# Attention on one core: scores over 32 rows, maxima of two heads at once, causal mask on VectorE and Pool

## The diff under test

- Score and maximum matmuls take 32 rows of `k_st` and `q_st`/`q_less`, the row group of the head; `k_one`, its zeros and its DMA are gone.
- The maxima of two heads go into one pair of PSUM banks. In layer 2 one `tensor_reduce` takes both; in layer 3 one `tensor_tensor_reduce` for each head adds the mask and takes the maximum. They are no longer negated: `subtract` subtracts them.
- In layer 3 both mask matmuls are gone; Pool's `affine_select` zeroes the masked part of the diagonal tile of `probs`, once a slot for four heads.
- PSUM: four banks for maxima (two before), two for scores (four before).
- In layer 3 the PV of a slot runs two slots later (one before); `probs` has a tile for each `kt`.
- In layer 3 the mean over a head is taken off the weights once, ahead, in place of off q and k in each batch; Pool's jobs for the heads are moved between its selects.
- Within a slot the order of the jobs is changed.

```diff
-        k_one = [sb(f"k_one{g}", [P, H4, N], F32R) for g in range(G)]
-        maxima = pair("maxima", [P, T, P])
-        probs = [sb(f"probs{i}", [P, N]) for i in range(2 * H4)]
+        maxima = pair("maxima", [P, T, H4, 32])
+        probs = [sb(f"probs{i}", [P, H4, N]) for i in range(T)]
...
-        best = Ring(sem, "best", bank[0:2], UNITS)
-        score = Ring(sem, "score", bank[2:6], G * T * H4)
+        best = Ring(sem, "best", [best_scores[:, 0:2, :], best_scores[:, 2:4, :]], PAIRS)
+        score = Ring(sem, "score", bank[0:2], G * T * H4)
...
             def maximum(ub, ug, n):                                   # TensorE
-                last = pe.matmul(bank[:, 0:keys(qt)], q_st[ug][:, qt * P:(qt + 1) * P], k_one[ug][:, h, 0:keys(qt)],
-                                 start=True, stop=not causal)
-                if causal:
-                    last = pe.matmul(bank[:, qt * P:(qt + 1) * P], ident16[:, :], after_q[:, :], start=False, stop=True)
+                for i, h in enumerate((h0, h1)):
+                    last = pe.matmul(bank[:, i, 0:keys(qt)], q_st[ug][32 * h:32 * h + 32, qt * P:(qt + 1) * P],
+                                     k_st[ug][32 * h:32 * h + 32, 0:keys(qt)], start=True, stop=True)
...
             def scores(b, par, g, kt, h):
-                last = pe.matmul(bank[:, rows(kt)], k_one[g][:, h, kt * P:(kt + 1) * P], q_less[g % 2][:, rows(kt)],
-                                 start=True, stop=not causal)
-                if causal:
-                    last = pe.matmul(bank[:, kt * P:(kt + 1) * P], ident16[:, :], after_k[:, :], start=False, stop=True)
-                last.then_inc(score.full, 1)
+                pe.matmul(bank[:, rows(kt)], k_st[g][32 * h:32 * h + 32, kt * P:(kt + 1) * P],
+                          q_less[g % 2][32 * h:32 * h + 32, rows(kt)], start=True, stop=True).then_inc(score.full, 1)
...
             def values(b, par, g, kt):
+                if causal:
+                    pe.wait_ge(past_only, (b * G + g) * T + (kt + 1))
+                pe.wait_ge(score.free, score.drained(b, n + H4 - 1))
...
-                        score_and_maximum(0)                          # TensorE, one slot
-                        score_and_maximum(1)
...
-                        score_and_maximum(2)
-                        score_and_maximum(3)
+                        if unit:
+                            maximum(*unit[0])
+                        scores(b, par, g, kt, 0)
+                        scores(b, par, g, kt, 1)
...
+                        if unit:
+                            maximum(*unit[1])
+                        scores(b, par, g, kt, 2)
+                        scores(b, par, g, kt, 3)
+                        if finished := valued(kind, b, par, g, kt):
+                            values(*finished)
...
             def maximum(ub, ug, n):                                   # VectorE
-                dve.tensor_reduce(maxima[ug % 2][:, qt, row:row + 1], bank[:, 0:keys(qt)], AX_X, ALU.max, negate=True)\
-                   .then_inc(best.free, 1)
+                if causal:
+                    dve.sem_inc(pair_seen, 1)
+                    for i, h in enumerate((h0, h1)):
+                        last = dve.tensor_tensor_reduce(
+                            bank[:, i, 0:keys(qt)], bank[:, i, 0:keys(qt)], after_q[:, N - keys(qt):N], 1.0, MASKED,
+                            ALU.add, ALU.max, maxima[ug % 2][:, qt, h, ROW_MAX:ROW_MAX + 1])
+                else:
+                    last = dve.tensor_reduce(maxima[ug % 2][:, qt, h0:h1 + 1, ROW_MAX], bank, AX_X, ALU.max)
+                last.then_inc(best.free, 1)
...
+            def keep_past(b, par, g, kt):                             # Pool
+                n = (g * T + kt) * H4
+                diagonal = probs[kt][:, :, kt * P:(kt + 1) * P]
+                pool.wait_ge(score.free, score.drained(b, n + H4 - 1))
+                pool.sem_inc(probs_seen, 1)
+                pool.affine_select(out=diagonal, in_=diagonal, compare_op=ALU.is_ge, fill=0.0, base=0,
+                                   pattern=[[0, H4], [1, P]], channel_multiplier=-1).then_inc(past_only, 1)
...
+                for g in range(G):                                    # Pool, layer 3
+                    for kt in range(T):
+                        keep_past(b, par, g, kt)
+                        if kind == "first" and (g, kt) == (0, 0):
+                            scale_heads(pool, norm, 1)
+                        if more and (g, kt) == (1, 0):
+                            head(b + 2, par)
+                        if more and (g, kt) == SQUARE_AT:
+                            square(kind, b, 0, b + 2)
+                        if more and (g, kt) == VAR_AT:
+                            scale_heads(pool, norm, b + 2)
```

More of the change, by code:

```diff
@@ L1000, in attention @@
     G, H4 = 4, 4
-    UNITS = T * H4
-    HALF = UNITS // 2
+    PAIRS = T * H4 // 2
+    HALF = PAIRS // 2
+    LAG = 2 if causal else 1
     ROW_MAX = 3 * HD
@@ L1021, in part @@
         for g in range(G):
+            late = more or later(g, 3)[0] == 0
             for kt in range(T):
[L1023 to L1032, removed]
+                whole = [JOB_AT[g, kt]] if more and (g, kt) in JOB_AT else []
+                if kt == 0:
+                    names += whole + ([("QS", g)] if late else [])
+                if kt == 1 and late:
+                    names.append(("KS", g))
+                if kt == LAG and not (kind == "first" and g == 0):
+                    names.append(("OT", g))
+                if kt == LAG + 1 and (more or later(g, 1)[0] == 0):
                     names.append(("MT", g))
+                if kt == 3:
+                    names += whole
         return names
@@ L1064, in attention @@
+            after_q = sb("after_q", [P, N])
         else:
             w_qk = pair("w_qk", [P, P])
-        bank = banks(8)
-        best = Ring(sem, "best", bank[0:2], UNITS)
-        score = Ring(sem, "score", bank[2:6], G * T * H4)
[L1069 to L1073, removed]
+        best_scores = ctx.enter_context(nc.psum_tensor(f"a{layer}_best_scores", [P, 4, N], F32))
@@ new lines, in attention @@
+        bank = banks(4)
+        best = Ring(sem, "best", [best_scores[:, 0:2, :], best_scores[:, 2:4, :]], PAIRS)
+        score = Ring(sem, "score", bank[0:2], G * T * H4)
+        pv = bank[2]
+        misc = Misc(sem, "misc", bank[3], pv, lists, (("QS", 0), ("MT", 0), ("QS", 2)))
+        pv_round, pv_free, hi_ready, k_ones_ready, select_zero, select_ready, v_zero, v_ones, dve_setup, dve_own = (
+            sem(n) for n in ("pv_round", "pv_free", "hi_ready", "k_ones_ready", "select_zero", "select_ready",
@@ L1074, in attention @@
                              "v_zero", "v_ones", "dve_setup", "dve_own"))
         if causal:
-            mask_zero, masks, silu_ready, gated, heads_done, mean_ready, sq_ready, ln_var, log_ready, rstd_ready, dve_ln, \
-                heads_ln = (sem(n) for n in ("mask_zero", "masks", "silu_ready", "gated", "heads_done", "mean_ready", "sq_ready",
-                                            "ln_var", "log_ready", "rstd_ready", "dve_ln", "heads_ln"))
+            mask_zero, mask_ready, silu_ready, gated, heads_done, sq_ready, ln_var, log_ready, rstd_ready, dve_ln, \
+                heads_ln, w_centred, past_only, pair_seen, probs_seen = (sem(n) for n in (
+                    "mask_zero", "mask_ready", "silu_ready", "gated", "heads_done", "sq_ready", "ln_var", "log_ready",
+                    "rstd_ready", "dve_ln", "heads_ln", "w_centred", "past_only", "pair_seen",
+                    "probs_seen"))
@@ L1106, in units, with heads_of @@
                 return []
-            first = (HALF, HALF + H4, 0, H4)[kt]
-            return [(b + db, ug, n) for n in range(first, first + H4)]
+            first = (HALF, HALF + 2, 0, 2)[kt]
+            return [(b + db, ug, n) for n in (first, first + 1)]
+        def heads_of(n):
+            return (QUERY_TILES[n // 2],) + ((2, 3) if n % 2 == 0 else (0, 1))
         def stacked(kind, b, g):
@@ L1115, in unit_count, with valued, square_heads @@
         def unit_count(b, g):
-            return (b * G + g) * UNITS
-        def groups(t):
-            return t[:, :, :, :].rearrange("p t h d -> p (t h) d")
+            return (b * G + g) * PAIRS
+        def valued(kind, b, par, g, kt):
+            g, kt, back = (g, kt - LAG, 0) if kt >= LAG else ((g - 1) % G, kt - LAG + T, int(g == 0))
+            return None if kind == "first" and back else (b - back, 1 - par if back else par, g, kt)
         def flat(t):
             return t[:, :, :, :].rearrange("p t h d -> p t (h d)")
[L1125 to L1129, removed]
+        def square_heads(eng, nb):
             eng.tensor_tensor(flat(sq), flat(qk), flat(qk), ALU.mult).then_inc(sq_ready, 1)
         def scale_heads(eng, chain, nb):
+            groups = qk[:, :, :, :].rearrange("p t h d -> p (t h) d")
```

(105 more changed lines are left out.)

91 lines of the change are left out of this document (37 added, 54 removed).

## The computation

```python
# layer 2: q, k, v = split of z @ W_qkv.T, 16 heads of 8
scores = einsum('bhnd,bhmd->bhnm', q, kk) / sqrt(8)
out = einsum('bhnm,bhmd->bhnd', softmax(scores), v)

# layer 3: k and q go through a layer norm over the 8 features of a head
k = _ln(k, kln_w, kln_b); q = _ln(q, qln_w, qln_b)      # mean, variance, weight, bias
dot = einsum('bqhs,bkhs->bhqk', q, k) / sqrt(8)
dot = where(triu(ones(t, t), k=1), -inf, dot)
out = einsum('bhqk,bkhs->bqhs', softmax(dot), v)
```

## The kernel as it stood

| what | value |
|---|---|
| time, median of 3 runs | 2661.74 us (2660.0 to 2662.64) |
| span of the profiled execution | 2662.4 us |
| TensorE (PE) busy | 2446.2 us, 92% |
| weight loads (PEld) busy | 1752.0 us, 66% |
| VectorE (DVE) busy | 1805.2 us, 68% |
| ScalarE (ACT) busy | 1405.1 us, 53% |
| Pool busy | 384.1 us, 14% |
| DMA issues `a_k_one<-a_k_st` | 256 of 64 KB, 2.0 us each to landing |

### Its profile

One profiled execution on the slowest core, in us unless ns is written; L12 is line 12 of the kernel. 1 busy time (PEld: TensorE's weight loads), 2 busy tenths in 40 slices (PEclk: granted clock), 3 DMA queues, 4 the chain that ended last, 5 costly groups with the idle time before them and its releaser, 6 DMA issues. The chain is left out here.

```text
span 2662.4 us, 47394 instructions
## 1 busy us (share of the span) xinstructions
PE 2446.2 (92%) x14808; PEld 1752.0 (66%) x14808; DVE 1805.2 (68%) x4539; ACT 1405.1 (53%) x2519; POOL 384.1 (14%) x357
## 2 busy tenths in 40 slices
PE   5888788769999999899999999999996899999988
PEld 3444355435555555599999989999996566666657
DVE  5778878877777777565656655665657666666656
ACT  2444322216666676555655555565554466666654
POOL 1111243330000000011011000110002111111211
PEclk8999899879999999899999999999998799999999
DMA  3000000000000000200000010000000000000001
GB/s 80 0 0 0 1 0 0 0 12 17 19 19 16 17 16 16 64 1 0 16 17 0 0 33 1 0 0 1 0 0 0 20 17 21 18 17 18 21 5 32
DMA packets 28631, 34.41 MB, mean 13 GB/s; under 512 B 6065, under 2 KB 14910, under 8 KB 28478
## 3 DMA queue, kind: packets, MB, share of 16 engines
q1 hardware_dynamic: 24426, 29.18, 4.2%
q10 hardware_dynamic: 4052, 3.39, 0.5%
HBM read 13.67 MB, written 2.10 MB: 6 GB/s over the span
## 5 line engine op out<-in xcount | busy, mean ns | idle before, releaser
L1590 DVE TENSOR_REDUCE a_maxima<-a_bank 128x1 f32<-128x512 f32 (+3 forms) x1024 | 573.0, 586 | 257.5 <-PE a_bank L1207 143.4
L1413 ACT ACTIVATE a_probs<-a_bank 128x512 f32<-128x512 f32 (+3 forms) x1024 | 498.2, 521 | 278.9 <-PE a_bank L1221 137.8
L1790 PE MATMUL moe_bank<-moe_w,moe_hT 128*128 128x128 f32 x4096 | 475.5, 276 | 0.0
L1790 PEld LDWEIGHTS moe_bank<-moe_w,moe_hT 128*128 128x128 f32 x4096 | 467.3, 192 | 2.5
L1842 ACT ACTIVATE moe_hT<-moe_bank,moe_b 128x512 f32<-128x512 f32 x512 | 349.6, 689 | 225.8 <-PE moe_bank L1781 222.3
L1221 PE MATMUL a_bank<-a_q_less,a_k_one 128*128 128x512 f32 (+3 forms) x1024 | 428.0, 422 | 7.9 <-issue 4.7
L1204 PE MATMUL a_bank<-a_k_one,a_q_st 128*128 128x512 f32 (+3 forms) x1024 | 421.1, 414 | 13.1 <-DVE a_maxima L1590 6.0
L1221 PEld LDWEIGHTS a_bank<-a_q_less,a_k_one 128*128 128x128 f32 x1024 | 196.7, 193 | 189.8 <-ACT a_probs L1413 141.1
L1966 DVE SCALAR_TENSOR_TENSOR all_xm<-moe_bank,moe_cw,all_xm 128x128 f32 x512 | 143.9, 343 | 210.9 <-PE moe_bank L1790 210.9
L128 POOL TENSOR_TENSOR all_ln_rstd<-all_ln_var,all_minus_half 128x4 f32<-128x4 f32 x75 | 77.4, 1032 | 1201.7 <-DVE all_ln_var L117 1200.3
L1204 PEld LDWEIGHTS a_bank<-a_k_one,a_q_st 128*128 128x128 f32 x1024 | 204.2, 200 | 67.6 <-DVE a_maxima L1590 49.5
(11 more groups left out here) (307 smaller groups left out, 3662.7 us busy)
## 6 DMA issues: line engine op xcount, KB each, us to landing
a_k_one<-a_k_st SPq DMA_DIRECT2D x256, 64.0 KB, 2.0
moe_w<-L_ffn_w SPq DMA_DIRECT2D x4, 1024.0 KB, 5.3
out<-all_x SPq DMA_DIRECT2D x8, 256.0 KB, 2.3
load_raw<-L_ffn_We SPq DMA_DIRECT2D x1, 512.0 KB
all_w<-L_ffn_w ACTq DMA_DIRECT2D x2, 256.0 KB
all_w_hidden<-L_attn_W_hidden ACTq DMA_DIRECT2D x1, 256.0 KB
load_raw<-L_attn_qkv_w SPq DMA_DIRECT2D x1, 192.0 KB
load_raw<-L_attn_W_qkv SPq DMA_DIRECT2D x1, 192.0 KB
```

What stands on the lines that cost most here:

```text
L1413: act.activation(probs[(kt % 2) * H4 + h][:, rows(kt)], bank[:, rows(kt)], ACT.Exp, scale=SCALE)\
L1590: dve.tensor_reduce(maxima[ug % 2][:, qt, row:row + 1], bank[:, 0:keys(qt)], AX_X, ALU.max, negate=True)\
L1790: last = pe.matmul(bank[:, t * P:(t + 1) * P], hT[e % 2][:, f, t * P:(t + 1) * P], w2[wpar][:, e, f, :], start=(f == 0), stop=(f == F - 1))
```

## A guess before measuring

TensorE was taken to set the pace in both attention layers. Savings of 64 us in layer 2 and 102 us in layer 3, together 166 us, were rounded down for lost TensorE clock to give 2505 us, range 2430 to 2595.

## On the chip

The edit cost 6.8% of the run time.

The changed kernel takes 2839.84 us (median of 4 runs, 2837.69 to 2849.47) against 2662.19 us: ratio 1.0676, 95% interval 1.0657 to 1.0696. It is 178 us slower; the forecast was 157 us faster. The span of the profiled execution is 2847.7 us.

What follows compares the result with a forecast made beforehand.

Steps and rivals of the forecast that it cites:

- a rounding of 9 us: Whole kernel: the 166 us saved in both attention layers, rounded down for lost TensorE clock, to reach 2505 us.
- The overlap of row groups: Score matmuls on different 32-row groups may overlap like PV's column groups: 0.15 us saved per pair, 0.6 us for four pairs.
- Layer 2: slots of 3.4 us: Layer 2 attention: overlap, less some coupling from two score buffers, makes slots 0.5 us shorter, 128 times: 64 us.
- Layer 3: slots of 2.95 us with the masks off TensorE: Layer 3 attention: masks give up 1.0 us, overlap some 0.3 us; VectorE and ScalarE then limit; 0.8 us less, 128 times: 102 us.
- the 1.0 us a slot that the masks were to give up: Layer 3, TensorE: a matmul with its mask matmul takes 0.36 us against 0.23 us without; eight masks save 1.0 us.
- The way to the other side: Both layers: no row-group overlap, masked maximum twice the plain; layer 3 slots 4.4 us, layer 2 loses 10 us; 2750 us; slower 0.07.

## Review

### Why the prediction was wrong

The forecast was 2505 us, 157 us less; the kernel takes 2840 us, 178 us more, and lies outside the range of 2430 to 2595 us.

**The main cause: score and maximum matmuls over 32 rows took TensorE's clock away in layer 3.** The forecast priced every matmul at the pace of before (0.23 us for 512 columns) and had the clock only in a rounding of 9 us. The granted clock of layer 3 went from 0.99 to 0.56, so PV's eight instructions took 1.94 us in place of 1.06 us and four transposes 1.12 us in place of 0.6. With score and maximum matmuls alone put back on 128 rows, the clock was 0.96 again, layer 3 fell from 685 to 582 us, and the kernel from 2840 to 2748 us: 92 of the 178 us. That run takes away the changes between 32 and 128 rows as well, so the 92 us are the price of both. That the clock by itself costs time is seen in layer 2 of the changed kernel, where a batch of 16 slots took 64.2 us at a clock of 1.00, 68.0 us at 0.92 and 72.4 us at 0.81. It was not idleness: in layer 3 TensorE was busy 160.8 of 200 us at the low clock and 155.9 of 200 us at the high one. In a stretch of TensorE alone, 100 back-to-back matmuls on one 32-row group took the clock from 1.00 to 0.50 with no gap at all. The Trainium skill, "TensorE: Matmul & The Clock Gate", Part 1, says that the gate follows "how busy the PE has been recently"; read as busy time, these runs contradict it, and the measurement decides: the engine was busy for all of that stretch.

**The overlap of row groups: right.** The forecast held that matmuls on different row groups overlap as PV's column groups do. Four 512-column matmuls took about 0.5 us at full clock, and alone, four groups in turn went at 0.058 us each against 0.23 us. So the mechanism was right. What it gave, once the changes of shape were paid, was 0.24 us a slot in layer 2 where the clock stayed up (64.2 us a batch of 16 slots against 68.0 us over 128 rows), not the 0.6 us booked for it, and where the clock fell even that went.

**A cost that was not in the sum: the change of shape.** Between a matmul over 128 rows and one over 32 TensorE loses 0.20 us at the upper clock and 0.29 us at the lower. The changed kernel groups its 32-row matmuls and still makes about three such changes a slot, 400 in layer 3; at 0.29 us each that is, as an estimate, some 120 us of TensorE's time there, with the PV matmuls, which use all 128 rows, counted as the other shape. Against it stands what the overlap saves. Where each 32-row matmul stood beside a 128-row mask matmul, in the kernel before with row groups alone, the kernel took 3355 us, and 512 added 128-row matmuls between 32-row ones in layer 3 cost 0.74 us each. The Trainium skill, "TensorEngine Tiling (Array Packing)", Key Properties, says that changing the tiling mode drains TensorE; the traces agree, with the 0.20 and 0.29 us above.

**Layer 2: slots of 3.4 us.** The forecast took the overlap off TensorE's busy time, added a little for the two score banks, and booked 0.5 us a slot. This step failed too: layer 2 took 576 us, 42 more, where 64 less were forecast. Even with the clock up all the way a slot took 4.0 us (64.2 us for 16), against 3.9 us before, while TensorE was busy for only 54.6 of the 64.2 us, VectorE for 46 and ScalarE for 43. So no engine's busy time sets this pace; the waits between them do, and the forecast had priced them too low. Of the parts of the change that can make them, two were measured: two score banks in place of four cost the kernel before 23 us in all, 5 of them in layer 2, and alternating score and maximum matmuls gave layer 2 back 28 us, in a kernel over 128 rows that also had PV moved forward, a move which had cost it 10 us.

**Layer 3: slots of 2.95 us with the masks off TensorE.** The pieces were priced rightly: the masked maximum starts every 0.65 us at 512 columns (the plain one 0.64 us), and Pool's select takes 0.64 us. But the 1.0 us a slot that the masks were to give up did not come: even with the clock at 0.96 layer 3 took 582 us, 45 us more than before, where 102 us less were forecast. Two score banks explain up to 17 us of that. The rest is open, and so the other 86 us of the 178 are only partly accounted for.

**The way to the other side** was put as row groups that do not overlap and a masked maximum of double cost. Neither happened: the kernel did come out slower, but not for the reason that was given.

### What to carry to other kernels

Before matmuls are cut down to a few rows to fit four of them side by side, read the granted clock of the stretch and ask what will be left to hold it: fewer rows in about the same busy time went with 0.56 in place of 0.96 here, and most of what else TensorE did then ran at half speed. Keep matmuls of one shape together, for a change between 128 and 32 rows costs nearly as much as a 512-column matmul (0.20 against 0.23 us). And do not book what is taken off the busiest engine as time saved: with TensorE at 54.6 us of 64.2 the slots were no shorter than before. Ask first which wait will end last once it is relieved, and try each part of the change alone.

### What the runs showed of the hardware

- TensorE fell to its lower clock while never idle, in one execution of a stretch of TensorE alone: 1.00 for the first 4.2 us of back-to-back matmuls on one 32-row group, 0.60 on the mean of the next 6 us, in which it fell, 0.50 for the remaining 28 us, and back to 1.00 under 128 rows, the 15.8 us of return at 0.86 on the mean. Four 32-row groups in turn kept 1.00 for the 11.6 us that they ran, and so did fp32 matmuls on 32-column groups for 13 us.
- Four 32-row groups in turn gave a 512-column matmul every 0.058 us, nearly four times the pace of 0.23 us.
- A switch between 128 and 32 rows, either way, cost 0.20 us at the upper and 0.29 us at the lower clock, and alternating the two shapes brought the clock to 0.50 as well.
- The masked maximum runs as two instructions, the operation (0.73 us at 512 columns) and a read of the accumulator of 0.14 us; one maximum follows another after 0.65 us, and the next operation starts together with the read.
